# Taking the nine identity transposes out of the last attention step of a cross-attention and expert kernel

## The chip, the core and the metric

The kernel runs on one core of a Trainium2 chip. The metric is the device time of one execution in microseconds; lower is better. Before the change, three runs gave a median of 333.46 us (333.24 to 333.83).

## What is computed

Sixteen sequences of 128 tokens with 256 features pass through one layer: a layer norm, cross attention with 16 heads of 16 features over a context of 128 tokens, a residual, a second layer norm, and a feed-forward stage in which each token goes to the one of eight experts that scores highest. All of it is f32.

```python
def reference(x, ctx, ...):
    # cross attention: queries from the normed x, keys and values from ctx
    Q = layernorm(x) @ Wq.T + bq;  K = ctx @ Wk.T + bk;  V = ctx @ Wv.T + bv
    attn = softmax(Q K^T / sqrt(16))          # per head, 16 heads
    x = x + (attn V) @ Wo.T + bo
    # experts: one of 8 per token
    n = layernorm(x)
    expert = argmax(n @ wr + br)
    h = gelu(n @ w1[expert] + b1[expert])     # 256 -> 1024
    return x + h @ w2[expert] + b2[expert]    # 1024 -> 256
```

## The kernel before

The kernel is written engine by engine: each engine has its own list of instructions, and semaphores hold them to each other. There is no scheduler; the order on TensorE is the order of the calls in its block.

**The attention stage** is a loop over the 16 sequences, `for b in range(NB)` (line 1018 on TensorE), one step for each. A step on TensorE calls, in this order: `scores(b)`; `weigh_values(b - 1)`, which weighs the values of the sequence before; `route(b - 3)`, the scores of the experts; `project_k(b + 1)`; `turn_peaks(b)`, which transposes the row maxima that VectorE found (line 625); `project_v(b + 1)`; `shifted_scores(b)`, which waits until VectorE has taken the maxima off the queries (line 633); `project_q(b + 2)`; `turn_x1(b - 2)` and `turn_x(b + 3)`, transposes of normed rows; and `project_o(b - 1)`, the output projection, which waits for VectorE's transpose of the weighed values (line 647). ScalarE takes the exponentials of the shifted scores (line 480), and VectorE adds the residual (line 655). So the keys, values and queries of later sequences fill the time in which TensorE would wait for VectorE and ScalarE.

**The last step**, b = 15, has no later sequence: `project_k`, `project_v`, `project_q` and `turn_x` have nothing to do. In their places stand two calls of `keep_busy` (line 870): `keep_busy(5)` behind `turn_peaks` and `keep_busy(4)` in the place of `turn_x1(13)`, which is called behind the loop instead. Each turn of `keep_busy` (line 872) transposes the 128x128 identity into columns 0 to 127 of the PSUM bank `K_BANK`. It waits for no semaphore and raises none. No key is projected any more in this step; the routing that uses `K_BANK` later has other columns (from 256).

At the start of the kernel the same kind of transposes stands at lines 987 and 988: 20 of them, into another bank, ahead of the first real work of TensorE.

**The expert stage** follows. The tokens are sorted into 23 slots of 128 rows, each of one expert. For each slot TensorE transposes the gathered rows (line 1075), multiplies them by the expert's first weights (line 1089) and, after ScalarE's gelu, by its second weights (line 1104). GpSimd gathers the rows and scatters the results; SyncE loads the first weights of each slot. The first slots are begun between the ends of the attention stage, with `project_o(15)`, `route(13)` to `route(15)` and the last transposes between them.

Of the kernel before, what the change touches and what calls it, by code (L numbers as in the profile page):

```python
# [14 lines left out]
def cross_attention_moe_kernel(nc, x, ctxT, wqT, bqT, wkT, bkT, wvT, bv, woT, bo, wr, br, w1, b1T, w2, b2, out):  # L15
    NB, S, D = x.shape
    P = 128
# [4 lines left out]
    E, _, F = w1.shape  # L22
# [21 lines left out]
    with ExitStack() as ctx:  # L44
        def sb(name, shape, dt=F32):
            return ctx.enter_context(nc.sbuf_tensor(name, shape, dt))
# [26 lines left out]
        ident = sb("ident", [P, P])  # L73
# [83 lines left out]
        S_BANK, U_BANK, K_BANK, M_BANK, V_BANK = banks[0:4], banks[4], banks[5], banks[6], banks[7]  # L157
# [26 lines left out]
        def live(b):  # L184
            return 0 <= b < NB
# [670 lines left out]
        def _(pe):  # L856
            t = nc.tensor

            def scores(b):
                pe.wait_ge(sm["q_taken"], b + 1)  # L860
                pe.wait_ge(sm["k_taken"], b + 1)
                wait_for(pe, "exp_done", b)
                for c in range(KC):
                    for j in range(STRIPS):
                        rows = slice(STRIP * j, STRIP * (j + 1))
                        ins = t.matmul(S_BANK[j][:, PAIR * P * c:PAIR * P * (c + 1)], q_whole[rows, b % 2, c],  # L866
                                       k_pair[rows, b % 2, c].rearrange("p i k -> p (i k)"), start=True, stop=True)
                ins.then_inc(sm["s_ready"], 1)

            def keep_busy(turns):  # L870
                for _ in range(turns):
                    t.transpose(K_BANK[:, 0:P], ident[:], ident[:])

            def weigh_values(b):
                pe.wait_ge(sm["exp_done"], b + 1)
                pe.wait_ge(sm["v_taken"], b + 1)
                wait_for(pe, "x1_done", b)
                if b == 0:
                    pe.wait_ge(sm["bo_done"], 1)
                    pe.wait_ge(sm["consts_pool"], 4)  # L880
                for c in range(KC):
                    for i in range(PAIR):
                        for j in range(STRIPS):
                            both = U_BANK[STRIP * j:STRIP * (j + 1), 2 * P * c:2 * P * (c + 1)]
                            ins = t.matmul(both.rearrange("p (t i s) -> p t i s", i=PAIR, s=STRIP)[:, :, PAIR - 1 - i],  # L885
                                           v_ones[:, b % 2, PAIR * (STRIPS * c + j + 1) - 1 - i].rearrange("p m d -> p (m d)"),
                                           probsT[:, j, PAIR * c + i], start=True, stop=True)
                ins.then_inc(sm["av_ready"], 1)
# [13 lines left out]
            def project_k(b):  # L902
                if b == 0:
                    pe.wait_ge(sm["wk_in"], 16)
                pe.wait_ge(ctx_in[group_of[b]], 16)
                wait_for(pe, "k_taken", b)
                for m in range(KC):
                    for c in range(KC):
                        ins = t.matmul(K_BANK[:, P * m:P * (m + 1)], wk_sb[:, c, P * m:P * (m + 1)], ctx_all[:, b, c],  # L909
                                       start=(c == 0), stop=(c == KC - 1))  # L910
                ins.then_inc(sm["k_ready"], 1)
# [9 lines left out]
            def project_v(b):  # L921
                if b == 0:
                    pe.wait_ge(sm["wv_in"], 16)
                wait_for(pe, "q_taken", b + 1)
                wait_for(pe, "logits_taken", b - 3)
                if b == FIRST + 4:
                    pe.wait_ge(sm["rank_saved"], 1)
                for c in range(KC):
                    ins = t.matmul(V_BANK[:, 0:D], ctx_all[:, b, c], wv_sb[:, c], start=(c == 0), stop=(c == KC - 1))
                ins.then_inc(sm["v_ready"], 1)  # L930

            def turn_x(b):
                pe.wait_ge(sm["xn_done"], b + 1)
                wait_for(pe, "q2_done", b - 2 if b > 2 else b - 1)
                wait_for(pe, "xT_taken", b)
                wait_for(pe, "x2T_taken", b - 5)
                for c in range(KC):
                    ins = t.transpose(M_BANK[:, D + P * c:D + P * (c + 1)], xn[:, b % 2, P * c:P * (c + 1)], ident[:])
                ins.then_inc(sm["xT_ready"], 1)
# [21 lines left out]
            def project_q(b):  # L961
                if b == 0:
                    pe.wait_ge(sm["wq_in"], 16)
                pe.wait_ge(sm["xT_taken"], b + 1)
                wait_for(pe, "v_taken", b)
                wait_for(pe, "q_taken", b)
                for m in range(KC):
                    for c in range(KC):
                        ins = t.matmul(V_BANK[:, P * m:P * (m + 1)], wq_sb[:, c, P * m:P * (m + 1)], xnT[:, c],  # L969
                                       start=(c == 0), stop=(c == KC - 1))  # L970
                ins.then_inc(sm["q_ready"], 1)
# [20 lines left out]
            def count_ranks(stage, bank):  # L992
                lo, hi, _ = STAGES[stage]
                m = hi - lo
                pe.wait_ge(sm["onehot_done"], stage + 1)
                t.matmul(bank[:, 0:(m + 1) * E], before[:], onehot[:, lo:hi + 1].rearrange("p b e -> p (b e)"), start=True, stop=False)
                for b in range(hi):
                    later = max(b + 1 - lo, 0)
                    ins = t.matmul(bank[:, later * E:(m + 1) * E], ones[:],
                                   onehot[:, b:b + 1].broadcast_to([P, m + 1 - later, E]), start=False, stop=(b == hi - 1))  # L1000
                ins.then_inc(sm["rank_ready"], 1)

            def name_tokens(stage, bank):
                lo, hi, mid = STAGES[stage]
                first, last = ((0, EARLY), (EARLY, SLOTS))[stage]
                if stage == 0:
                    pe.wait_ge(sm["v_taken"], NB)
                else:
                    pe.wait_ge(sm["rank_taken"], 2)
                pe.wait_ge(sm["place_hot_dve"], stage + 2)  # L1010
                pe.wait_ge(sm["place_hot_pool"], sum(h - m for _, h, m in STAGES[:stage + 1]))
                pe.wait_ge(sm["chosen_done"], stage + 1)
                for b in range(hi):
                    ins = t.matmul(bank[:, 0:last - first], place_hot[:, b], chosen[:, b, 0:last - first],
                                   start=(b == 0), stop=(b == hi - 1))
                ins.then_inc(sm["ids_ready"], 1)

            for b in range(NB):
                scores(b)
                if b == FIRST + 5:  # L1020
                    name_tokens(0, IDS[0])
                if b == 0:
                    project_v(0)
                    turn_x(1)
                if b == 1:
                    project_q(2)
                if live(b - 1):
                    weigh_values(b - 1)
                if b == 1:
                    turn_x(3)  # L1030
                if b == FIRST + 3:
                    pe.wait_ge(sm["q_taken"], b + 2)
                    count_ranks(0, RANKS[0])
                if live(b - 3):
                    if b == FIRST + 5:
                        pe.wait_ge(sm["ids_taken"], 1)
                    route(b - 3)
                if live(b + 1):
                    project_k(b + 1)
                turn_peaks(b)  # L1040
                if b == NB - 1:
                    keep_busy(5)
                if b == 0:
                    project_q(1)
                elif live(b + 1):
                    project_v(b + 1)
                shifted_scores(b)
                if b == 0:
                    project_v(1)
                if live(b + 2) and b > 0:  # L1050
                    project_q(b + 2)
                if b == NB - 1:
                    keep_busy(4)
                elif live(b - 2):
                    turn_x1(b - 2)
                if b == 0:
                    turn_x(2)
                    project_bv()
                elif live(b + 3):
                    turn_x(b + 3)  # L1060
                if live(b - 1):
                    project_o(b - 1)
# [112 lines left out]
```

## Time and profile before

| what | value |
|---|---|
| median of 3 runs | 333.46 us (333.24 to 333.83) |
| the profiled execution | 333.26 us |
| its span, first to last instruction | 331.3 us |
| TensorE matmul busy | 311.9 us, 94% of the span |
| VectorE, ScalarE, GpSimd busy | 150.4, 135.7, 157.0 us |
| mean granted TensorE clock over the span | 0.994 |

The profile is of one execution. Times count from the span's start. PE is TensorE's matmuls, PEld its loads of weights, DVE is VectorE, ACT is ScalarE, POOL is GpSimd. A transpose on TensorE is shown as a MATMUL with `ident` among its sources. [...] Matmuls overlap: one is shown from its start to its end, and the next can start before that end, so the spacing of a run of them is shorter than the duration of one.

### The profile page before, as it was taken

Reading aid. Unit: us, or ns where it says so; the run is one execution under the profiler, and the core shown is the slowest. Engines: PE = TensorE matmul, PEld = TensorE weight load, DVE = VectorE, ACT = ScalarE, POOL = GpSimd, SP = SyncE. Lnnn points to the kernel's source line nnn. Section 1 sums busy time; section 2 is a strip of 40 time slices with the busy share of each in tenths; the row PEclk is TensorE's granted clock in tenths of the full one; section 3 lists DMA queues with packets and bytes.
Section 4 is the critical chain, followed back from the end, with each engine's and each line's share of the span. In section 5 each row is a group of like instructions: output and inputs, shape, how many; then the busy total and the mean of one; then the engine's idle time right before and its main releaser. Section 6 shows DMA issues by size and latency. Waiting matters only on the chain. (4 is left out here: it accounts for less than half of the span.)

```text
span 331.3 us, 8667 instructions
## 1 busy us (share of the span) xinstructions
PE 311.9 (94%) x3061; PEld 273.5 (83%) x3061; DVE 150.4 (45%) x334; ACT 135.7 (41%) x369; POOL 157.0 (47%) x397
## 2 busy tenths in 40 slices
PE   7899999999999999878998999999999999999990
PEld 6677778888887788658897999999999999999990
DVE  2657887778778888875641111121121112112200
ACT  2565555555555565443421323342222334222220
POOL 5788667667777756685347223322222321111111
PEclk9999999999999999999999999999999999999997
DMA  5992555455400110741467864555665554555000
GB/s 156 323 348 86 162 160 160 161 160 160 160 34 34 35 36 32 269 140 41 159 239 270 300 196 178 180 185 179 247 204 191 174 195 145 161 192 193 12 0 0
DMA packets 28696, 51.84 MB, mean 156 GB/s; under 512 B 3117, under 2 KB 18607, under 8 KB 28528
## 3 DMA queue, kind: packets, MB, share of 16 engines
q1 hardware_dynamic: 24720, 43.00, 38.0%
q0 software_dynamic: 2944, 8.13, 8.7%
q8 instruction: 25, 0.41, 0.5%
q10 hardware_dynamic: 992, 0.17, 0.3%
q14 instruction: 15, 0.12, 0.1%
HBM read 45.01 MB, written 7.21 MB: 158 GB/s over the span
## 5 line engine op out<-in xcount | busy, mean ns | idle before, releaser
L1104 PE MATMUL scores_all<-w_sb,hT 128*128 x368 | 83.0, 379 | 0.3 <-issue 0.3
L1104 PEld LDWEIGHTS scores_all<-w_sb,hT 128*128 128x128 f32 x368 | 68.3, 190 | 9.0 <-issue 0.6
L390 POOL DMA_INDIRECT out<-y_sb,scatter_i x23 | 23.1, 1006 | 107.9 <-DVE y_sb L824 101.7
L515 ACT ACTIVATE hT<-scores_all,b_sb 128x128 f32<-128x128 f32 x96 | 27.5, 368 | 53.8 <-PE scores_all L1089 53.2
L515 ACT ACTIVATE hT<-bank,b_sb 128x128 f32<-128x128 f32 x88 | 25.3, 368 | 54.7 <-PE bank L1089 54.4
L1089 PE MATMUL scores_all<-xeT,w_slot 128*128 128x128 f32 x384 | 45.3, 275 | 0.6 <-issue 0.6
L1089 PEld LDWEIGHTS scores_all<-xeT,w_slot 128*128 128x128 f32 x384 | 44.8, 192 | 1.3 <-issue 0.8
L1089 PE MATMUL bank<-xeT,w_slot 128*128 128x128 f32 x352 | 41.6, 276 | 1.0 <-issue 0.6
L1089 PEld LDWEIGHTS bank<-xeT,w_slot 128*128 128x128 f32 x352 | 41.0, 192 | 1.7 <-issue 1.2
L809 DVE COPY xeT<-bank 128x256 f32<-128x256 f32 x20 | 8.5, 425 | 66.6 <-PE bank L1075 66.6
L625 DVE TENSOR_REDUCE peaks<-scores_all 128x16 f32<-128x2048 f32 x16 | 36.6, 2291 | 0.4 <-PE scores_all L866 0.2
L480 ACT ACTIVATE probsT<-scores_all 128x2048 f32<-128x2048 f32 x16 | 30.1, 1880 | 14.4 <-PE scores_all L948 14.4
L824 DVE TENSOR_TENSOR y_sb<-gathered,scores_all 128x256 f32<-128x256 f32 x23 | 9.7, 421 | 52.8 <-PE scores_all L1104 52.8
L462 ACT ACTIVATE k_pair<-bank,bk_pair,own 128x128 f32<-128x128 f32 x64 | 24.1, 456 | 14.0 <-PE bank L909 14.0
L396 POOL DMA_INDIRECT gathered<-records,gather_i x23 | 22.6, 985 | 10.7 <-issue 6.4
L948 PEld LDWEIGHTS scores_all<-q_pair,k_pair 32*128 32x128 f32 x512 | 15.7, 186 | 8.1 <-DVE q_pair L633 8.1
L948 PE MATMUL scores_all<-q_pair,k_pair 32*128 32x128 f32 x512 | 18.8, 283 | 2.1 <-DVE q_pair L633 0.6
L866 PE MATMUL scores_all<-k_pair,q_whole 32*128 32x256 f32 x256 | 18.3, 400 | 0.9 <-ACT q_whole L494 0.8
L299 POOL TENSOR_TENSOR root<-spread,minus_half 128x1 f32<-128x1 f32 x32 | 17.7, 554 | 2.7
L969 PE MATMUL bank<-xnT,wq_sb 128*128 128x128 f32 x128 | 18.4, 287 | 0.4 <-DMA wq_sb<-in_wqT 0.4
L909 PE MATMUL bank<-gathered,wk_sb 128*128 128x128 f32 x128 | 18.0, 283 | 0.0
L885 PE MATMUL bank<-probsT,v_ones 128*32 128x128 f32 x512 | 17.3, 276 | 0.6 <-DVE record L655 0.6
(155 smaller groups left out, 422.9 us busy)
## 6 DMA issues: line engine op xcount, KB each, us to landing
w_slot<-in_w SPq DMA_DIRECT2D x23, 1024.0 KB, 5.7
w_sb<-in_w SPq DMA_DIRECT2D x8, 1024.0 KB, 5.8
records<-record SPq DMA_DIRECT2D x16, 256.0 KB, 2.3
gathered<-in_x SPq DMA_DIRECT2D x3, 512.0 KB, 7.8
gathered<-in_ctxT SPq DMA_DIRECT2D x3, 512.0 KB, 7.5
b_sb<-in_b SPq DMA_DIRECT2D x1, 1024.0 KB, 10.6
gathered<-records,gather_i POOLq DMA_INDIRECT x23, 4.5
out<-y_sb,scatter_i POOLq DMA_INDIRECT x23, 2.4
```

What stands on the lines that cost most here:

```text
L390: g.indirect_dma_start(out=out[:, :], out_offset=bass.IndirectOffsetOnAxis(ap=scatter_i[:, s:s + 1], axis=0), in_=y_sb[:, s % Y_RING], in_ ...
L396: g.indirect_dma_start(out=gathered[:, s], out_offset=None, in_=rows, in_offset=bass.IndirectOffsetOnAxis(ap=gather_i[:, s:s + 1], axis=0))\
L462: ins = a.activation(k_pair[:, b % 2, c, i], K_BANK[:, P * c:P * (c + 1)], ACT.Identity, scale=own[:, i:i + 1], bias=bk_pair[:, i, c:c + 1])
L480: ins = a.activation(probsT[:].rearrange("p j h k -> p (j h k)"), scores_all[:], ACT.Exp, scale=SCALE)
L515: ins = a.activation(hT[:, s % 2, c], H_BANK[s % 2][c // 4][:, P * (c % 4):P * (c % 4 + 1)], ACT.Gelu, bias=b1_sb[:, bass.ds(e * FC + c, 1)])
L625: ins = v.tensor_reduce(spots, scores_all[:].rearrange("p (j c i k) -> p j c i k", j=STRIPS, c=KC, k=P), AX_X, ALU.max)
L866: ins = t.matmul(S_BANK[j][:, PAIR * P * c:PAIR * P * (c + 1)], q_whole[rows, b % 2, c], k_pair[rows, b % 2, c].rearrange("p i k -> p (i k ...
L909: ins = t.matmul(K_BANK[:, P * m:P * (m + 1)], wk_sb[:, c, P * m:P * (m + 1)], ctx_all[:, b, c], start=(c == 0), stop=(c == KC - 1))
L948: ins = t.matmul(S_BANK[j][:, P * h:P * (h + 1)], k_pair[rows, b % 2, c, i], q_pair[rows, b % 2, i, c], start=True, stop=True)
L969: ins = t.matmul(V_BANK[:, P * m:P * (m + 1)], wq_sb[:, c, P * m:P * (m + 1)], xnT[:, c], start=(c == 0), stop=(c == KC - 1))
L1089: ins = t.matmul(H_BANK[s % 2][f // 4][:, P * (f % 4):P * (f % 4 + 1)], w1_slot[:, s % 2, c, P * f:P * (f + 1)], xeT[:, s % 2, c], start=( ...
L1104: ins = t.matmul(Y_BANK[s % 2][:, 0:D], hT[:, s % 2, c], w2_flat[:, bass.ds(e * (FC * D) + c * D, D)], start=(c == 0), stop=(c == FC - 1))
```

## The change

The function `keep_busy` and its two calls are taken out. `turn_x1(b - 2)` stays out of the last step, as before; it is called behind the loop for sequence 13. Nothing else is changed.

```diff
--- before.py
+++ after.py
@@ -867,10 +867,6 @@
                                        k_pair[rows, b % 2, c].rearrange("p i k -> p (i k)"), start=True, stop=True)
                 ins.then_inc(sm["s_ready"], 1)
 
-            def keep_busy(turns):
-                for _ in range(turns):
-                    t.transpose(K_BANK[:, 0:P], ident[:], ident[:])
-
             def weigh_values(b):
                 pe.wait_ge(sm["exp_done"], b + 1)
                 pe.wait_ge(sm["v_taken"], b + 1)
@@ -1038,8 +1034,6 @@
                 if live(b + 1):
                     project_k(b + 1)
                 turn_peaks(b)
-                if b == NB - 1:
-                    keep_busy(5)
                 if b == 0:
                     project_q(1)
                 elif live(b + 1):
@@ -1049,9 +1043,7 @@
                     project_v(1)
                 if live(b + 2) and b > 0:
                     project_q(b + 2)
-                if b == NB - 1:
-                    keep_busy(4)
-                elif live(b - 2):
+                if live(b - 2) and b < NB - 1:
                     turn_x1(b - 2)
                 if b == 0:
                     turn_x(2)
```

## Rows read from the trace of the kernel before

**Rows 1.** The page: TensorE's share of the span; the granted clock in 40 slices.
```profile
PE 311.9 (94%) x3061; PEld 273.5 (83%) x3061; DVE 150.4 (45%) x334; ACT 135.7 (41%) x369; POOL 157.0 (47%) x397
...
PEclk9999999999999999999999999999999999999997
```

**Rows 2.** Windows in the expert stage: busy us (and instructions) of each engine.
```profile
core 0: us, PE busy (x) PEld busy (x) DVE busy (x) ACT busy (x) POOL busy (x), PEclk, DMA share, GB/s
...
200.00:250.00 50.00, 50.00 (x346) 47.11 (x345) 8.90 (x21) 15.30 (x54) 13.54 (x14) 1.00 0.57 197
250.00:300.00 50.00, 50.00 (x347) 47.11 (x346) 8.90 (x21) 15.87 (x56) 9.27 (x11) 1.00 0.53 179
```

**Rows 3.** Timeline of the last attention step: start, us, engine, line, operation.
```profile
start us, us, engine line op out<-in xcount [idle before <-releaser]
...
139.88 2.27 DVE L625 TENSOR_REDUCE peaks<-scores_all 128x16 f32<-128x2048 f32 x1
...
140.44 0.61 PE L899 MATMUL bank<-wr_sb,x2T 128*128 128x8 f32 x4
...
142.21 0.44 PE L918 MATMUL bank<-ident,peaks 128*128 128x128 f32 x2 [1.16 <-DVE peaks L625]
...
142.69 0.87 DVE L633 SCALAR_TENSOR_TENSOR q_pair<-bank,top,q_pair 128x256 f32<-128x256 f32 x2 [0.53 <-PE bank L918]
...
143.61 1.17 PE L948 MATMUL scores_all<-q_pair,k_pair 32*128 32x128 f32 x32 [0.42 <-DVE q_pair L633]
...
144.85 1.88 ACT L480 ACTIVATE probsT<-scores_all 128x2048 f32<-128x2048 f32 x1 [3.60 <-PE scores_all L948]
144.96 0.45 DVE L647 STREAM_TRANSPOSE oT<-weighed 128x256 f32<-128x256 f32 x1
...
145.46 1.13 PE L976 MATMUL bank<-wo_sb,oT 128*128 128x256 f32 x4
...
146.63 0.42 DVE L655 TENSOR_TENSOR record<-bank,gathered 128x256 f32<-128x256 f32 x1 [1.22 <-PE bank L976]
...
147.20 1.08 PE L885 MATMUL bank<-probsT,v_ones 128*32 128x128 f32 x32 [0.61 <-DVE record L655]
```

**Rows 4.** The same timeline: the turns of the identity.
```profile
142.48 0.71 PE L872 MATMUL bank<-ident 128*128 128x128 f32 x5
...
144.72 0.66 PE L872 MATMUL bank<-ident 128*128 128x128 f32 x4
```

**Rows 5.** Timeline of step 14: two releases by VectorE, what follows on TensorE, and the exponentials.
```profile
133.50 0.87 DVE L633 SCALAR_TENSOR_TENSOR q_pair<-bank,top,q_pair 128x256 f32<-128x256 f32 x2
...
135.90 0.45 DVE L647 STREAM_TRANSPOSE oT<-weighed 128x256 f32<-128x256 f32 x1
...
134.43 1.17 PE L948 MATMUL scores_all<-q_pair,k_pair 32*128 32x128 f32 x32 [0.21 <-DVE q_pair L633]
...
136.39 1.13 PE L976 MATMUL bank<-wo_sb,oT 128*128 128x256 f32 x4 [0.42 <-DVE oT L647]
...
135.67 1.88 ACT L480 ACTIVATE probsT<-scores_all 128x2048 f32<-128x2048 f32 x1 [0.90 <-PE scores_all L948]
```

**Rows 6.** Windows of 4 us (columns as in rows 2): start, last step, what follows.
```profile
6.00:10.00 4.00, 2.75 (x20) 2.11 (x18) 0.72 (x3) 2.12 (x6) 2.74 (x12) 1.00 0.92 277
...
140.00:144.00 4.00, 2.42 (x43) 1.90 (x38) 3.47 (x4) 0.17 (x1) 2.75 (x4) 1.00 0.52 169
144.00:148.00 4.00, 3.30 (x67) 2.52 (x64) 2.57 (x9) 3.13 (x2) 3.38 (x10) 1.00 0.45 132
148.00:152.00 4.00, 3.39 (x36) 2.82 (x27) 3.27 (x11) 1.25 (x5) 2.86 (x9) 1.00 0.18 68
```

**Rows 7.** Transposes by line: durations in ns (least, median, most), first and last start.
```profile
L988 PEld LDWEIGHTS bank<-ident x20: 182/231/231, 1.7 to 5.6; 128*128 128x128 f32 x20
L988 PE MATMUL bank<-ident x20: 421/421/476, 1.7 to 5.8; 128*128 128x128 f32 x20
...
L938 PEld LDWEIGHTS bank<-ident,xn x2: 143/144/145, 6.8 to 6.8; 128*128 128x128 f32 x2
L938 PE MATMUL bank<-ident,xn x2: 273/302/332, 6.8 to 6.9; 128*128 128x128 f32 x2
...
L872 PEld LDWEIGHTS bank<-ident x9: 139/140/142, 142.4 to 145.0; 128*128 128x128 f32 x9
L872 PE MATMUL bank<-ident x9: 272/273/329, 142.5 to 145.1; 128*128 128x128 f32 x9
```

**Rows 8.** Timeline of TensorE at the start.
```profile
1.73 4.53 PE L988 MATMUL bank<-ident 128*128 128x128 f32 x20 [1.73 <-POOL ident L263]
6.76 0.44 PE L938 MATMUL bank<-ident,xn 128*128 128x128 f32 x2 [0.51 <-POOL xn L313]
```

**Rows 9.** The end: the last matmuls in the timeline; windows of 1 us (columns as in rows 2).
```profile
317.68 5.78 PE L1104 MATMUL scores_all<-w_sb,hT 128*128 x26
...
326.00:327.00 1.00, 0.00 (x0) 0.00 (x0) 0.00 (x0) 0.00 (x0) 0.00 (x0) 1.00 0.03 1
327.00:328.00 1.00, 0.00 (x0) 0.00 (x0) 0.00 (x0) 0.00 (x0) 0.00 (x0) 0.54 0.00 0
328.00:329.00 1.00, 0.00 (x0) 0.00 (x0) 0.00 (x0) 0.00 (x0) 0.00 (x0) 0.50 0.00 0
```

## The prediction

> **What bounds the kernel now.** I read the page's busy shares and slices first. TensorE is busy 94% of the span, and the granted clock stands in the top digit of every slice but the last [rows 1]. The windows of 50 us come next: from 200 to 300 us TensorE is busy in every microsecond, while VectorE and ScalarE are busy for a third of it or less [rows 2]. So the expert stage is bound by TensorE, and what is lost before it at about 150 us is not caught up later. Last I read the timeline of the final attention step (b = 15), where the change lies. There TensorE is not the bound. The order of work is: VectorE's maxima run from 139.88 to 142.15; TensorE turns the peaks at 142.21; VectorE shifts the queries from 142.69 to 143.56; TensorE makes the shifted scores at 143.61; ScalarE's exponentials run from 144.85 to 146.73. Beside them VectorE's last transpose of the weighed values ends at 145.41, TensorE's output projection starts at 145.46, the residual runs from 146.63 to 147.05, and the last weighing of values starts at 147.17 to 147.20 [rows 3]. Every start of TensorE in this chain comes 0.05 to 0.15 us after the end of another engine's work.
>
> **Part one, the nine turns as work.** Before, five turns of the identity start at 142.48 and are done at 142.48 + 0.71 = 143.19; four start at 144.72 and are done at 145.38 [rows 4]. They write only columns 0 to 127 of K_BANK, which nobody reads afterwards, wait for nothing and signal nothing. What follows the five is the shifted scores, which wait for the queries until 143.56: the turns are done 0.37 us earlier. What follows the four is the output projection, which waits for the transpose until 145.41: the turns are done 0.03 us earlier. Both covers are whole, so taking the nine out pays nothing by itself. The gap from release to start says the same: 143.56 to 143.61 and 145.41 to 145.46 with turns ahead, and in step 14, which has none, 133.50 + 0.87 = 134.37 to 134.43 and 135.90 + 0.45 = 136.35 to 136.39 [rows 3, 5]. The bounds: nothing below, and above it all that could be queued behind the turns, 0.05 us twice. I take 0.0, by the gaps of step 14. VectorE and ScalarE are not slowed either: the exponentials of the two steps take 1.88 us each and the two query shifts 0.87 us [rows 3, 5]. No DMA, no queue of SyncE or GpSimd and no wait is moved; turn_x1(13) was not called inside the last step before and isn't after.
>
> **Part two, what the nine turns do for the clock.** They are the only thing that keeps TensorE occupied while VectorE and ScalarE work. In 140 to 144 us TensorE is busy 2.42 of 4 us [rows 6]. Of the first five, 142.48 to 142.65 lies under the turn of the peaks (142.21 + 0.44), so 143.19 - 142.65 = 0.54 us is theirs alone and 1.88 us is left. In 144 to 148 it is 3.30 us, of which the four turns alone hold 145.38 - 144.78 = 0.60, and 2.70 is left. Over the eight microseconds that is 4.6 of 8; the next thinnest stretch at full clock, 6 to 10 us, has 2.75 of 4 [rows 6]. So the changed kernel enters a state that this trace doesn't contain: after the start, and before the end, the clock never fell here, with the turns in place.
>
> What the trace does show is the price. At the start twenty such turns run from 1.73 us, each 421 ns with weight loads of 231 ns; in the last step a turn takes 273 ns with loads of 140 ns [rows 7]. [...] All twenty are at the low level, the last one starting at 5.8 us; the next transposes, at 6.76 us, take 273 ns at least, with loads of 144 ns [rows 7, 8]. From first activity to the rise it was thus between 5.8 - 1.73 = 4.1 and 6.76 - 1.73 = 5.0 us. At the other end the last matmul is done at 317.68 + 5.78 = 323.46, and the granted clock falls soon after 327 us [rows 9].
>
> If the clock falls in the last step, I price the low stretch at 4.5 us, the middle of 4.1 and 5.0. Work on TensorE takes twice as long in it; waits for VectorE and ScalarE stay. TensorE's share without the turns is 2.70 / 4 = 0.68 in 144 to 148 and 3.39 / 4 = 0.85 in 148 to 152 [rows 6], 0.76 in the mean. A stretch that took x before takes x (1 + 0.76) at the low clock; 4.5 / 1.76 = 2.56, so the loss is 4.5 - 2.56 = 1.9 us. From below: with 4.1 us, the share of 0.68 and every wait absorbed by the longer work, 4.1 - 4.1 / 1.36 = 1.1 us. From above: with 5.0 us and TensorE never waiting, 5.0 / 2 = 2.5 us. The expert stage passes such a loss on whole, since it is bound by TensorE [rows 2].
>
> Do the turns count for that clock at all? The row says yes: nothing but twenty turns ran ahead of the rise between 5.8 and 6.76 us [rows 7, 8]. [...]
>
> **The rivals.**
> [...]
>
> [...]
>
> Rival B, slower still: the clock falls early and the first stretch at the low level, itself full of waits, doesn't bring it back; two stretches of 4.5 us cost 3.8 us, 337.1. For it: the last step is as thin as said. Against: behind 150 us TensorE is nearly always busy [rows 2], as in the twenty turns that ended the low stretch at the start.
>
> Rival C, faster: the turns do stand in the way. The four end only 0.03 us ahead of the release, and the record's ends are modelled; if they truly ended later, up to their 0.66 us [rows 4] could come back, together with the 0.1 us of both gaps: 332.5. It decides if output projection starts earlier than 0.05 us after the transpose. Against: step 14 has the same gap without turns [rows 5].
>
> **How the numbers follow.** The profiled execution took 333.26 us (span 331.3 and 2.0 around it), 0.20 below the median of 333.46 and at the lower end of the three runs (333.24 to 333.83). Forecast: 333.26 + 0.0 + 1.9 = 335.2. I give the forecast 0.50, rival A 0.39, rival B 0.05, rival C 0.06. A measurement of this kernel can tell about 0.2%, or 0.67 us, from no change; the forecast's smallest loss, 1.1 us, lies above that. So slower is 0.50 + 0.05 = 0.55, less 0.01 for a fall whose loss is hidden; same is 0.39 and that 0.01; faster is 0.06. The range must hold both large cases: from rival A with 0.3 us below the lowest run, 332.9, to the highest run with the largest loss, 333.83 + 2.5 = 336.3. It leaves out rival B and most of C, about 0.1. Cases of two signs hold the chance; the forecast's own range is 333.26 + 1.1 = 334.4 to 336.3.
>
> **What would show it.** Part one is right if the shifted scores start 0.05 us after the second query shift and the output projection 0.05 us after the transpose, at the times of before. The forecast is right if the granted clock column shows less than 1.00 somewhere in 142 to 156 us, if transposes there take some 421 ns rather than 273, and if the expert stage is shifted by 1.1 to 2.5 us with its own length unchanged. It is wrong if the clock column stays at 1.00 there: then A holds if the stage starts when it did, C if it starts earlier. A fall later than 156 us, or one that comes back again and again, would make the price wrong.

## The result and the profile after

| | before | after |
|---|---|---|
| median | 333.84 us (333.24 to 334.82, 20 executions) | 335.58 us (334.35 to 338.12, 20 executions) |
| ratio | | 1.0061, 95% interval 1.0045 to 1.0077 |
| the profiled execution, its span | 333.26, 331.3 | 334.88, 333.2 |
| mean granted clock of the profiled execution | 0.994 | 0.988 |

The change makes the kernel slower, by 1.7 us at the median, clear of the 0.2% that a measurement can tell. The page of after, to be read beside [rows 1], already shows where:

```profile
PE 313.0 (94%) x3052; PEld 274.6 (82%) x3052; DVE 150.7 (45%) x334; ACT 135.6 (41%) x369; POOL 157.4 (47%) x397
...
PEclk9999999999999999979999999999999999999997
```

Nine matmuls fewer take 1.1 us more of TensorE's time, and the eighteenth of the 40 slices (141.6 to 149.9 us) has lost its top digit. Windows of 1 us from the last attention step of after (columns as in [rows 2]):

```profile
143.00:144.00 1.00, 0.38 (x2) 0.14 (x2) 0.58 (x2) 0.00 (x0) 0.95 (x1) 1.00 0.49 111
144.00:145.00 1.00, 0.65 (x12) 0.65 (x16) 0.97 (x3) 0.00 (x0) 0.74 (x1) 0.69 0.74 209
145.00:146.00 1.00, 1.00 (x24) 1.00 (x24) 0.93 (x3) 0.00 (x0) 0.87 (x3) 0.50 0.64 209
146.00:147.00 1.00, 1.00 (x13) 0.69 (x7) 0.15 (x1) 0.49 (x1) 0.79 (x3) 0.50 0.71 205
147.00:148.00 1.00, 1.00 (x4) 0.63 (x2) 0.00 (x0) 1.00 (x1) 0.72 (x4) 0.60 0.14 53
148.00:149.00 1.00, 0.39 (x9) 0.23 (x12) 0.74 (x2) 0.98 (x2) 1.00 (x2) 1.00 0.00 0
```

The third number from the end is the granted clock, as a share of full speed. It goes from 1.00 to 0.50 and back here, and inside the low stretch the windows read 0.50. The part of each window at the low level is thus twice what is missing from 1.00, so the low stretch is 0.62 + 1.00 + 1.00 + 0.80 = 3.4 us, from 144.4 to 147.8. The timeline of after, to be read beside [rows 3]:

```profile
142.94 0.44 PE L914 MATMUL bank<-ident,peaks 128*128 128x128 f32 x2 [1.15 <-DVE peaks L625]
...
143.42 0.88 DVE L633 SCALAR_TENSOR_TENSOR q_pair<-bank,top,q_pair 128x256 f32<-128x256 f32 x2 [0.53 <-PE bank L914]
...
144.35 2.09 PE L944 MATMUL scores_all<-q_pair,k_pair 32*128 32x128 f32 x32 [0.97 <-DVE q_pair L633]
...
146.37 1.82 PE L972 MATMUL bank<-wo_sb,oT 128*128 128x256 f32 x4
...
148.80 1.08 PE L881 MATMUL bank<-probsT,v_ones 128*32 128x128 f32 x32 [0.61 <-DVE record L655]
...
151.32 1.95 PE L1081 MATMUL scores_all<-xeT,w_slot 128*128 128x128 f32 x16
```

The clock fell just as the shifted scores began: 32 matmuls take 2.09 us instead of 1.17, and the output projection 1.82 instead of 1.13. From the turn of the peaks to the last weighing of values it is 148.80 - 142.94 = 5.86 us, against 147.20 - 142.21 = 4.99 before: 0.87 us. Of the 1.9 us between the two spans, that is all that the low stretch cost in this pair. 0.73 us was there ahead of the step (142.21 against 142.94). Some of it comes from the start, where the clock rose later in this execution: the first two transposes of real work still took 0.69 us, against 0.44 in [rows 8]. This is read from the durations, since the clock column says 1.00 from 0 to 8 us in both traces: the two transposes of the peaks take 0.44 us where the column says 1.00 in the last step, and 0.69 us where it says 0.50 (second trace of the changed kernel, below).

```profile
6.73 0.69 PE L934 MATMUL bank<-ident,xn 128*128 128x128 f32 x2 [0.47 <-POOL xn L313]
```

The rest of the 0.73 us came in small delays. Another 0.3 us came behind the step, net. The experiments say what of this belongs to the change.

### The profile page after: what moved, and what is told of

Same layout as the page of the kernel before. It is cut to its first block and busy times, and to the rows that moved or that the text cites. A ratio compares the mean times of both kernels' runs of the same rounds, so it can differ in the third digit from the quotient of the medians.

```text
span 333.2 us, 8649 instructions
## 1 busy us (share of the span) xinstructions
PE 313.0 (94%) x3052; PEld 274.6 (82%) x3052; DVE 150.7 (45%) x334; ACT 135.6 (41%) x369; POOL 157.4 (47%) x397
## 5 line engine op out<-in xcount | busy, mean ns | idle before, releaser
L944 PEld LDWEIGHTS scores_all<-q_pair,k_pair 32*128 32x128 f32 x512 | 16.7, 194 | 8.7 <-DVE q_pair L633 8.6
L944 PE MATMUL scores_all<-q_pair,k_pair 32*128 32x128 f32 x512 | 19.9, 293 | 2.6 <-DVE q_pair L633 1.2
```

What stands on the lines that cost most here:

```text
L944: ins = t.matmul(S_BANK[j][:, P * h:P * (h + 1)], k_pair[rows, b % 2, c, i], q_pair[rows, b % 2, i, c], start=True, stop=True)
```

## The experiments

**The changed kernel again.** Nothing is edited.

> The changed kernel once more, to see its spread and a second trace. Clock theory: the granted clock falls below 1.00 in or just behind the last attention step in this trace too (143 to 152 us), the median stands 1.0 to 2.3 us above the kernel before, and slower executions have a longer time at 1.2 GHz. Rival (code placement: 18 instructions fewer shift where later code is loaded, and the lost time lies in the small delays of steps 2, 13 and 14 and at the late gathers): the same delays of 0.2 us stand again at the same places, and the clock of the last step may as well stay at 1.00.

Measured: 335.94 us median (334.80 to 338.26, 10 executions), 1.0060 (1.0034 to 1.0086) against the kernel before. In its trace, windows of 4 us:

```profile
138.00:142.00 4.00, 2.79 (x62) 2.10 (x54) 3.82 (x6) 0.33 (x2) 2.19 (x3) 0.98 0.64 249
142.00:146.00 4.00, 2.84 (x35) 2.22 (x35) 2.76 (x7) 0.00 (x0) 3.19 (x6) 0.50 0.63 164
146.00:150.00 4.00, 3.39 (x32) 2.52 (x36) 1.77 (x8) 3.36 (x3) 2.65 (x9) 0.50 0.29 106
150.00:154.00 4.00, 3.45 (x33) 2.69 (x25) 2.32 (x7) 1.12 (x3) 1.84 (x6) 0.74 0.17 66
```

and in its timeline:

```profile
142.19 0.69 PE L914 MATMUL bank<-ident,peaks 128*128 128x128 f32 x2 [1.15 <-DVE peaks L625]
143.85 2.09 PE L944 MATMUL scores_all<-q_pair,k_pair 32*128 32x128 f32 x32 [0.97 <-DVE q_pair L633]
145.87 2.08 PE L972 MATMUL bank<-wo_sb,oT 128*128 128x256 f32 x4
148.56 1.94 PE L881 MATMUL bank<-probsT,v_ones 128*32 128x128 f32 x32 [0.61 <-DVE record L655]
150.42 0.69 PE L954 MATMUL bank<-ident,record 128*128 128x128 f32 x2
150.91 0.63 PE L1067 MATMUL bank<-ident,gathered 128*128 128x128 f32 x2
...
152.35 1.95 PE L1081 MATMUL scores_all<-xeT,w_slot 128*128 128x128 f32 x16
```

Here the clock falls at about 141.9, ahead of the turn of the peaks, and stays low for 0.16 + 4.00 + 4.00 + 2.08 = 10.2 us. The timeline of before goes on behind [rows 3] with

```profile
148.21 0.44 PE L958 MATMUL bank<-ident,record 128*128 128x128 f32 x2
148.49 0.38 PE L1075 MATMUL bank<-ident,gathered 128*128 128x128 f32 x2
...
149.73 1.95 PE L1089 MATMUL scores_all<-xeT,w_slot 128*128 128x128 f32 x16
```

From the turn of the peaks to the first expert matmul it is thus 149.73 - 142.21 = 7.52 us in before, 151.32 - 142.94 = 8.38 in after and 152.35 - 142.19 = 10.16 here. So one low stretch costs 0.9 us and the other 2.6 us. This trace lies 0.02 us ahead of that of before at the turn of the peaks, so nothing of its loss is from the start. The small delays of after, ahead of the step, don't come again: the rival of code placement falls for them.

The executions of the changed kernel order by mean granted clock roughly as by time. Of the first 20: eleven at 0.985 to 0.988 with 334.35 to 336.18 us, four at 0.982 to 0.983 with 335.55 to 335.88, five at 0.971 to 0.976 with 337.74 to 338.12. None is at 0.992 or above, the values of kernels whose clock stays up (below).

**Nine narrow matmuls in place of the nine turns.**

```diff
-                    t.transpose(K_BANK[:, 0:P], ident[:], ident[:])
+                    t.matmul(K_BANK[:, 0:8], ident[:], ident[:, 0:8], start=True, stop=True)
```

> The kernel before, with the nine turns replaced by nine matmuls of the identity with 8 columns: the number of TensorE instructions and their places stay, nearly all of the occupied time goes (its result is not used, as that of the turns). Clock theory: the clock falls in the last step as without the turns, 1.0 to 2.3 us above the kernel before. Rival (code placement): as fast as the kernel before, within 0.2%.

Measured: 337.55 us median (337.31 to 338.96, 6 executions), 1.0112 (1.0090 to 1.0135). The matmuls stand where the turns stood. Each is recorded as two, so there are 18 weight loads where the turns had nine. The kernel is slower than with none, and its loss of 3.7 us is above the 1.0 to 2.3 that were expected. Windows of 4 us and the timeline:

```profile
142.00:146.00 4.00, 3.58 (x32) 3.56 (x36) 2.98 (x7) 0.00 (x0) 3.21 (x6) 0.57 0.60 163
146.00:150.00 4.00, 4.00 (x31) 3.58 (x28) 0.00 (x0) 2.92 (x2) 2.06 (x7) 0.50 0.29 111
150.00:154.00 4.00, 3.06 (x38) 1.92 (x36) 2.95 (x12) 0.96 (x4) 1.59 (x7) 0.65 0.01 2
```

```profile
142.42 0.62 PE L918 MATMUL bank<-ident,peaks 128*128 128x128 f32 x2 [1.15 <-DVE peaks L625]
142.83 2.14 PE L872 MATMUL bank<-ident 128*128 128x8 f32 x10
144.90 2.09 PE L948 MATMUL scores_all<-q_pair,k_pair 32*128 32x128 f32 x32
```

The placement rival falls: it expected the time of before. The clock is low for 3.4 + 4.0 + 2.8 = 10.2 us, and now the replacements themselves are in the way: at a granted clock of 0.50 the first five take 2.14 us and the shifted scores start 144.90 - 142.42 = 2.48 us after the turn of the peaks. Without anything in between, at the same low clock, it was 143.85 - 142.19 = 1.66 in the second trace of the changed kernel.

The fall itself comes ahead of the narrow matmuls: the turn of the peaks at 142.42 already takes 0.62 us instead of 0.44, and the first of them follows at 142.83. So this trace shows that they didn't bring the clock back for 10.2 us. That they don't hold it either rests on the mean clocks of the six executions, all of 0.972 to 0.978. TensorE is recorded as busy for 3.58 and 4.00 of 4 us from 142 to 150 us, and the clock stays low.

**Nine plain matmuls of 128 columns.**

```diff
-                    t.transpose(K_BANK[:, 0:P], ident[:], ident[:])
+                    t.matmul(K_BANK[:, 0:P], ident[:], ident[:], start=True, stop=True)
```

> The kernel before, with the nine transposes replaced by nine plain matmuls of the identity with the identity, 128 columns each. If transposes count for the clock as any matmul does: same as the kernel before, within 0.2%, and granted clock 1.00 in 140 to 150 us. [...]

Measured: 334.56 us median (333.28 to 335.24, 12 executions), 1.0005 (0.9989 to 1.0021): not to be told from the turns by the time. These matmuls are recorded as two each as well, and at the full clock four of them take 1.16 us, where four turns take 0.66 [rows 4]. So nine transposes do no worse than nine plain matmuls that hold TensorE longer. From the narrow ones these differ in the columns alone, and they are 3.0 us faster: neither the number nor the place of the instructions makes the difference. But this trace had a surprise:

```profile
142.00:146.00 4.00, 3.56 (x32) 3.34 (x36) 3.00 (x7) 0.00 (x0) 3.21 (x6) 0.60 0.64 175
146.00:150.00 4.00, 3.39 (x61) 2.85 (x60) 1.24 (x5) 3.23 (x3) 2.29 (x8) 0.97 0.31 115
```

```profile
146.60 1.16 PE L872 MATMUL bank<-ident 128*128 128x128 f32 x8
```

The clock does fall in it, for 3.2 + 0.2 = 3.4 us, with nine full matmuls in place. So the trace of before, with 1.00 all through, might not speak for all its executions. The mean clock of this execution is 0.991, so a mean near 0.991 doesn't say by itself whether the clock fell.

**The kernel before again, twice.** Nothing is edited.

> The kernel before, one more trace. About half of its executions have a mean granted clock of 0.990 or less, the others 0.991 to 0.996. If the former are those in which the clock falls in the last step in spite of the nine turns, a trace of one of them shows 0.50 for some 3 us between 140 and 150 us, and from the turn of the peaks on it loses 0.4 to 0.9 us against the trace without a fall. Rival (the fall is elsewhere, or the low time is that of the start): 1.00 in the last step whatever the mean is.

> As the run before it, for a trace of the other group if the first shows none with a fall.

The first took 333.42 us, with 1.00 through the last step. The second took 333.73 us, and shows the fall:

```profile
142.00:146.00 4.00, 3.38 (x39) 2.97 (x39) 3.11 (x7) 0.00 (x0) 3.21 (x6) 0.57 0.59 158
146.00:150.00 4.00, 3.24 (x49) 2.33 (x44) 2.19 (x11) 3.70 (x5) 3.33 (x10) 1.00 0.33 119
```

```profile
142.62 0.69 PE L918 MATMUL bank<-ident,peaks 128*128 128x128 f32 x2 [1.15 <-DVE peaks L625]
143.10 1.27 PE L872 MATMUL bank<-ident 128*128 128x128 f32 x5
...
143.35 0.88 DVE L633 SCALAR_TENSOR_TENSOR q_pair<-bank,top,q_pair 128x256 f32<-128x256 f32 x2 [0.78 <-PE bank L918]
...
144.31 1.81 PE L948 MATMUL scores_all<-q_pair,k_pair 32*128 32x128 f32 x32
146.04 0.66 PE L872 MATMUL bank<-ident 128*128 128x128 f32 x4
...
150.71 1.95 PE L1089 MATMUL scores_all<-xeT,w_slot 128*128 128x128 f32 x16
```

The low stretch is 3.4 us, in which the five turns take 1.27 us instead of 0.71; the four behind the scores run at the full clock again. The fall comes ahead of all nine: the turn of the peaks at 142.62 already takes 0.69 us instead of 0.44. So in this execution the turns stood too late to prevent it, and what lies ahead of it is the wait for the maxima (1.15 us), which they leave open. From the peaks to the first expert matmul it is 150.71 - 142.62 = 8.09 us, 0.6 more than the 7.52 of the trace of before shown above.

Of 79 executions of the kernel before whose clock is on record, 42 have a mean of 0.987 to 0.990 (median 334.13 us) and 37 of 0.991 to 0.996 (median 333.63). The border is not sharp: one lies at 0.990 and six at 0.991. The changed kernel has a mean of 0.971 to 0.988 in all 30. So the nine turns don't prevent the fall; by the means, they make it rarer and shorter.

**One group of turns at a time.** Either call of `keep_busy` is taken out alone.

> The five turns behind the turn of the peaks are kept, the four ahead of the output projection are not. Clock theory: the thin place is from 141 to 144.3 us, so the five hold most of it; a fall in some of the executions only, median 0 to 0.6 us above the kernel before, fewer slow executions than without all nine. Rival (each turn counts alike): about four ninths of the 1.7 us of the changed kernel, 0.8 us above.

> The four turns ahead of the output projection are kept, the five behind the turn of the peaks are not. [...] Median 1.0 to 2.5 us above the kernel before, at least as slow as the changed kernel. Rival (each turn counts alike): five ninths of 1.7 us, 0.9 us above.

With the first five alone: 334.48 us median (333.49 to 335.04), 1.0015 (1.0003 to 1.0028). With the last four alone: 335.43 us (333.95 to 337.05), 1.0035 (1.0021 to 1.0049). The five behind the peaks are the ones that matter most: without them all twelve executions have a clock of 0.990 or less, with them five of twelve stay above. That the place counts more than the number is not settled by this, since five turns are also more than four: the intervals are 0.1 to 0.9 and 0.7 to 1.6 us above before, and the rival's 0.8 and 0.9 lie inside them. In the trace with the last four alone the low stretch is 6.8 us and the four turns run low, with 421 to 474 ns each instead of 272 to 329 [rows 7]:

```profile
145.32 2.09 PE L948 MATMUL scores_all<-q_pair,k_pair 32*128 32x128 f32 x32 [0.97 <-DVE q_pair L633]
147.34 1.11 PE L872 MATMUL bank<-ident 128*128 128x128 f32 x4
148.24 1.91 PE L976 MATMUL bank<-wo_sb,oT 128*128 128x256 f32 x4
```

They delay the output projection by 0.9 us: it starts 148.24 - 145.32 = 2.92 us after the shifted scores, against 145.87 - 143.85 = 2.02 at the low clock without them (second trace of the changed kernel).

**All nine ahead of the turn of the peaks.** They stand in the 1.16 us in which TensorE waits for the maxima [rows 3].

```diff
+                if b == NB - 1:
+                    keep_busy(9)
                 turn_peaks(b)
-                if b == NB - 1:
-                    keep_busy(5)
```

(and the four ahead of the output projection go as well.)

> All nine turns in one block ahead of the turn of the peaks, in the 1.16 us in which TensorE waits for the maxima; none behind it. The nine take about 1.0 us, so nothing is delayed by them. Clock theory, if any work in the step will do: clock 1.00 there and the time of the kernel before within 0.2%. Clock theory, if the work must stand close behind the idle places of the shifted scores and the output projection: a fall in part of the executions, 0.3 to 1.5 us above. Rival (code placement): as the kernel before, since the number of instructions is the same.

Measured: 333.98 us median (333.09 to 337.48, 12 executions), 1.0008 (0.9982 to 1.0035). Eight executions stay at 0.993 to 0.995, below 334.2 us; one is at 0.986 and three at 0.976 to 0.977, above 337 us. Of the two forms of the clock theory the second holds in kind: this closes one thin place and opens another behind the peaks. Its size was missed, since the three lie more than 3 us above before and not 0.3 to 1.5. The profiled execution is one of the three. There the clock falls at 145.9, the low stretch of 10.2 us reaches into the expert stage, and the first 16 expert matmuls, which wait for nothing, take nearly double:

```profile
142.67 0.44 PE L918 MATMUL bank<-ident,peaks 128*128 128x128 f32 x2
...
152.60 3.62 PE L1087 MATMUL scores_all<-xeT,w_slot 128*128 128x128 f32 x16
```

That is 3.62 us instead of 1.95. This execution ended 4.4 us behind the trace of before, of which 142.67 - 142.21 = 0.46 was there at the turn of the peaks.

**More turns than before.** Nine ahead of the peaks are added to the nine of before (eighteen); to these, four behind the output projection (twenty-two); or nine ahead of the peaks and five behind them (fourteen).

```diff
+                if b == NB - 1:
+                    keep_busy(9)
                 turn_peaks(b)
                 if b == NB - 1:
                     keep_busy(5)
```

> The kernel before with nine more turns of the identity ahead of the turn of the peaks, in the 1.16 us in which TensorE waits for the maxima. If the executions of the kernel before above 334.3 us are those in which the clock falls in spite of its nine turns, these vanish: all executions within 333.1 to 334.1 us, median 0.1 to 0.5 us below the kernel before, clock 1.00 through the last step. Rival (those executions have another cause, such as a late first rise of the clock at the start): the same two groups as in the kernel before, median within 0.1 us.

> As with nine more turns ahead of the turn of the peaks, and four more behind the output projection of the last step, in the 0.6 us in which TensorE waits for the residual. If the wait for the residual is a second place at which the clock can go, this is the steadier of the two, all executions within 333.1 to 334.1 us. If it isn't, the same as with eighteen turns, within 0.1 us. Rival (the turns delay the last weighing of values): slower by up to 0.3 us.

> Nine turns ahead of the turn of the peaks and five behind it, without the four ahead of the output projection. If the place that decides is the wait for the maxima, this is as steady as eighteen turns: median within 0.1% of it, no execution above 334.3 us. If each of the three waits can lose the clock by itself, a part of the executions falls, as with nine turns ahead of the peaks alone, where some stand above 337 us.

| turns | median (range), 12 executions | mean clock of the executions | against before |
|---|---|---|---|
| fourteen | 333.49 (332.94 to 334.00) | 0.992 to 0.996 | 0.9984 (0.9973 to 0.9995) |
| eighteen | 333.61 (332.95 to 334.10) | 0.992 to 0.996 | 0.9984 (0.9971 to 0.9997) |
| twenty-two | 333.42 (332.97 to 333.85) | 0.992 to 0.996 | 0.9987 (0.9976 to 0.9997) |

The executions of the kernel before above 334.3 us are gone in all three, and the clock stands at 1.00 through the last step in the one trace of each. So the rival, by which those executions had another cause than the fall, doesn't hold. Fourteen turns are enough; the four ahead of the output projection bring nothing that these runs can tell once the other two waits are filled, and neither do the four behind it. Fourteen, in a window and in the timeline:

```profile
142.00:146.00 4.00, 2.78 (x43) 2.21 (x42) 2.81 (x7) 1.11 (x1) 3.15 (x5) 1.00 0.61 160
```

```profile
140.94 1.18 PE L872 MATMUL bank<-ident 128*128 128x128 f32 x9
142.24 0.44 PE L918 MATMUL bank<-ident,peaks 128*128 128x128 f32 x2
142.52 0.71 PE L872 MATMUL bank<-ident 128*128 128x128 f32 x5
143.65 1.17 PE L948 MATMUL scores_all<-q_pair,k_pair 32*128 32x128 f32 x32 [0.42 <-DVE q_pair L633]
145.50 1.13 PE L976 MATMUL bank<-wo_sb,oT 128*128 128x256 f32 x4 [0.68 <-DVE oT L647]
```

The wait of 1.16 us ahead of the peaks is filled, and every wait is over at the time it was over before: 143.65 - 142.24 = 1.41 us from peaks to scores, against 143.61 - 142.21 = 1.40 [rows 3]. These versions are faster than both kernels, by 0.3 to 0.5 us at the median against the one before, with intervals that end below 1.

## Why the prediction was right, and where not

**Part one held.** The turns cost nothing as work, as long as the clock is high: in after, the shifted scores start at 144.35, 0.05 us after the queries (143.42 + 0.88 = 144.30), and in the trace of fourteen nine turns ahead of the peaks delay nothing. The forecast didn't ask what becomes of the cover at the low clock. There the five turns just fit: in the second trace of before they last until 144.37 by the record (143.10 + 1.27), the queries are done at 143.35 + 0.88 = 144.23, and the scores start at 144.31, 0.08 us later. Narrow matmuls there cost 2.48 - 1.66 = 0.8 us and the last four turns 0.9.

**The mechanism held.** Without the turns the clock falls in the last step: both traces of the changed kernel show it there, and all 30 executions on record have the mean clock of a fall. That it is no shift of code is shown by the narrow and the plain matmuls, the same number of instructions in the same places with 3.0 us between them. What it is about a full-sized turn that keeps the clock was not taken apart.

**"The clock never fell here, with the turns in place" was wrong.** It rested on one trace. In 42 of 79 executions the mean clock of the kernel before is that of a fall, and one trace shows one. The forecast weighed the stretch from 140 to 148 us, which the turns fill in part. The stretch around the wait for the maxima is thin as well: TensorE is busy for 2.79 of 4 us from 138 to 142 us, in the first trace of before and in the second of the changed kernel, and the stretch that the forecast called the next thinnest has 2.75 [rows 6]. No turn stood in that wait. Measured beside the versions with eighteen and twenty-two turns, the kernel before has a mean of 333.94 us (35 executions) and these two have 333.46 (24), so it already loses an estimated 0.5 us to the fall.

**The price was mis-sized twice, and the errors cancelled.** The forecast took a low stretch of 4.5 us that costs 1.9, 0.43 us for each us at the low level. Two of its premises the runs bear out. The twenty turns at the start do run at the low level: in the trace with the last four turns alone, where the column says 0.50, a turn takes 421 ns at least with loads of 227 ns in the middle, near the 421 and 231 of the start [rows 7]. And TensorE's work takes about twice as long there: the spacing of the turns is (4.53 - 0.42) / 19 = 0.216 us at the start against (0.71 - 0.27) / 4 = 0.110 in the last step [rows 4, 8], that of 16 expert matmuls (3.62 - 0.42) / 15 = 0.213 us in the low stretch of the trace with nine turns ahead of the peaks against (1.95 - 0.28) / 15 = 0.111 in before. The length was too short. Neither traced stretch lies between 4.1 and 5.0 us (3.4 and 10.2). The mean clock of the 20 executions of after is 0.983, with eighteen turns 0.994, so the low time is longer by an estimated (0.9938 - 0.9828) x 2 x 333 = 7.3 us in the mean, not by 4.5. The price for each us was too high: after's mean of 335.96 us lies 2.5 above 333.46, which is 2.5 / 7.3 = 0.34. In the traces it is 0.86 / 3.4 = 0.25 and 2.64 / 10.2 = 0.26, counted to the first expert matmul. Two steps failed. The share of 0.76 was too high for a stretch that begins with the thin part of the step: in the second trace of the changed kernel the six pieces of TensorE between the peaks and the expert stage are longer by 0.25 + 0.92 + 0.95 + 0.86 + 0.25 + 0.25 = 3.5 us in 10.2 us. And "waits for VectorE and ScalarE stay" isn't so: 0.8 us of the 3.5 didn't reach the first expert matmul, 0.68 of it in the place of the last four turns (144.78 to 145.46), where TensorE no longer waits. The lower bound, with every wait absorbed, gave 1.1 / 4.1 = 0.27 and was the better one to stand on for this step. A low stretch that reaches into the expert stage costs more: with nine turns ahead of the peaks 4.4 - 0.46 = 3.9 us in 10.2, which is 0.38. Together: 2.5 us, less the 0.5 that before loses itself, is 2.0 us between the means and 1.7 between the medians, where 1.9 was said. The direction and the cause were reasoned; that the size came so near was luck.

**Rival B was put too low.** It had 0.05, on the ground that TensorE is nearly always busy behind 150 us. Five of the 20 executions of after lie at 337.74 to 338.12 us, and 337.1 was its time. The second trace of the changed kernel shows its condition: the last step itself, full of waits, didn't bring the clock back for 10.2 us. But that execution took 335.93 us, since its low stretch ended as the expert stage began, so it isn't one of the slow kind. The trace with nine turns ahead of the peaks took 337.48 us with a stretch of the same length that began 4 us later and held the first 16 expert matmuls. The five slow executions of after may be of that kind; none of them has a trace, so this is not shown.

**Rival A**, by which the clock stays up (0.39), doesn't hold: no execution of the changed kernel on record has a clock as in the kernels that stay up. **Rival C** doesn't either: without the four turns, at the full clock, the projection starts 145.50 - 143.65 = 1.85 us after the shifted scores (fourteen), and with them 145.46 - 143.61 = 1.85 [rows 3].

**"The expert stage passes such a loss on whole"** held, with a side effect that isn't the clock's. From the first expert matmul to the slots from 181 us on, the pair before and after gains another 0.3 us; TensorE waits 0.4 us for gathered rows in after:

```profile
178.57 0.44 PE L1067 MATMUL bank<-ident,gathered 128*128 128x128 f32 x2 [0.41 <-DMA gathered<-records,gather_i]
```

The trace with the first five turns, in which the clock stayed at 1.00 until the last matmul was done, waits 0.4 us at the same place. So it comes and goes between executions; what sets it was not tried.

## What to carry to other kernels

Where TensorE waits for other engines in a row of short gaps, look at the granted clock of that stretch in several executions and at their mean clocks, not in one trace: this kernel had the mean clock of a fall in 42 of 79 executions and showed none of it in the one profiled. Its filler that nobody waits for was free at the full clock, where it ended before the wait did (the four turns 0.03 us before); at 0.50 the same four delayed the output projection by 0.9 us. In this kernel full-sized filler in the two waits ahead of and behind the peaks was enough, either wait alone was not, and filler of 8 columns made things worse; sizes in between were not tried. The price of a low stretch is its length times what TensorE's work adds there after the waits have absorbed their part: in these traces about a quarter in this step, 0.38 where it reached into the expert stage, and 1.67 of 3.62 us for expert matmuls that wait for nothing.

## What the runs showed of the hardware that was not expected

The granted clock fell to 0.50 without any idle time above 1.2 us: in after, the waits ahead of the fall are 1.15 and 0.97 us, and no wait of TensorE from 8 us on is longer.

One program has several clock histories. The low stretches read from the traces are 3.4 us (after, second trace of before, nine plain matmuls), 6.8 us (last four turns) and 10.2 us (after again, narrow matmuls, nine ahead of the peaks), and the fall comes at 141.9 in one trace of the changed kernel and at 144.4 in the other. The one with the later fall is the one whose clock rose later at the start (its first two transposes of real work took 0.69 us instead of 0.44). What sets the moment of the fall was not tried.

Small matmuls, with as many weight loads as the plain ones of 128 columns (18), didn't bring the clock back: after falls at nearly the same place (142.3 to 142.8 us) the low stretch is 10.2 us with nine of 8 columns and 3.4 us with nine of 128 or with the turns. All six executions with the small ones had a mean clock of 0.972 to 0.978.
